# Multi-query attention with queries turned by DMA, and a reordered expert routing, in an eight-stage kernel on one core

**Profile.** How to read it: one execution, slowest core, us unless ns; L and a number is a source line. 1 busy time by engine, 2 the same in 40 slices (tenths; PEclk the granted TensorE clock), 3 DMA queues, 4 the chain that set the end, 5 groups by cost and what they waited for, 6 DMA issues and landing times. The chain is left out here.

```text
span 2791.4 us, 41723 instructions
## 1 busy us (share of the span) xinstructions
PE 2320.7 (83%) x15744; PEld 1134.9 (41%) x15744; DVE 1989.0 (71%) x3793; ACT 1532.9 (55%) x2071; POOL 876.0 (31%) x942
## 2 busy tenths in 40 slices
PE   6887579999999999778754992999999999964695
PEld 2232334344344444356553770222223222254474
DVE  7999857578677777655683226999999999577232
ACT  6776365656556555343431321588888888752231
POOL 4666311011011011020154542571533601135444
PEclk8999789999999999989866995899999999976898
DMA  3000000000000000000202312303122131021323
GB/s 110 0 0 1 20 1 1 1 1 1 1 1 1 1 1 1 3 4 1 79 32 60 106 59 81 65 13 65 25 43 43 30 60 16 9 91 36 88 91 126
DMA packets 167336, 95.32 MB, mean 34 GB/s; under 512 B 111457, under 2 KB 151649, under 8 KB 167137
## 3 DMA queue, kind: packets, MB, share of 16 engines
q1 hardware_dynamic: 157920, 73.50, 10.8%
q0 software_dynamic: 9216, 19.15, 2.0%
HBM read 32.42 MB, written 35.03 MB: 24 GB/s over the span
## 5 line engine op out<-in xcount | busy, mean ns | idle before, releaser
L2653 DVE TENSOR_REDUCE full_mxh<-full_p 128x1 f32<-128x512 f32 x1024 | 623.1, 681 | 32.7 <-PE full_p L2744 32.4
L2588 ACT ACTIVATE full_PT<-full_p 128x1024 f32<-128x1024 f32 x512 | 524.1, 1024 | 131.7 <-PE full_p L2756 119.5
L2744 PE MATMUL full_p<-full_KT,full_QT 48*128 48x512 bf16 x1024 | 349.7, 395 | 20.4 <-issue 15.6
L1035 DVE TENSOR_TENSOR mqa_sums<-mqa_sums,mqa_pT 128x1024 f32<-128x1024 f32 x224 | 309.1, 1420 | 59.7 <-ACT mqa_pT L945 47.1
L2773 PE MATMUL full_pO<-full_PT,full_V 128*9 128x256 f32 x4096 | 317.5, 382 | 10.6 <-ACT full_OT L2570 7.7
L945 ACT ACTIVATE mqa_pT<-mqa_pS 128x1024 f32<-128x1024 f32 x224 | 220.9, 1024 | 178.8 <-PE mqa_pS L1200 134.8
L2756 PE MATMUL full_p<-full_QM,full_KT 64*128 64x512 bf16 x1024 | 310.1, 383 | 0.8 <-DVE full_mxh L2653 0.8
L1200 PE MATMUL mqa_pS<-mqa_qT,mqa_kT 128*128 128x512 f16 x1152 | 278.5, 380 | 0.0
L853 POOL TENSOR_TENSOR mqa_q<-mqa_qn,mqa_q 128x1024 f16<-128x1024 f32 x32 | 76.3, 2385 | 637.4 <-DVE mqa_q L1011 637.4
L1821 ACT ACTIVATE moe_QKV<-moe_ps 128x512 f32<-128x512 f32 (+1 forms) x192 | 99.1, 526 | 257.6 <-PE moe_ps L2184 256.1
L1218 PE MATMUL mqa_pO<-mqa_pT,mqa_kv 128*64 128x512 f32 x896 | 217.6, 607 | 0.0
(11 more groups left out here) (440 smaller groups left out, 3873.0 us busy)
## 6 DMA issues: line engine op xcount, KB each, us to landing
moe_rows<-rows_in SPq DMA_DIRECT2D x32, 264.0 KB, 4.7
moe_W<-in_moe_w SPq DMA_DIRECT2D x32, 256.0 KB, 3.1
parts<-zeros SPq DMA_DIRECT2D x32, 256.0 KB, 4.3
rows_in<-zeros SPq DMA_DIRECT2D x20, 264.0 KB, 5.1
moe_HA<-parts SPq DMA_DIRECT2D x8, 512.0 KB, 6.6
moe_odd<-parts SPq DMA_DIRECT2D x8, 512.0 KB, 7.3
parts<-moe_y,moe_place POOLq DMA_INDIRECT x160, 2.2
moe_rows<-rows_in SPq DMA_DIRECT2D x16, 132.0 KB, 4.7
```

Of the source, the lines that this page charges most:

```text
L1035: dve.tensor_tensor(total, total, exps(g, half), ALU.add).then_inc(s["summed"], 1)
L2588: act.activation(PT[:, j % 4, :], p2[:, 2 * (j % 2):2 * (j % 2) + 2, :].rearrange("p a c -> p (a c)"), ACT.Exp).then_inc(s["exped"], 1)
L2653: dve.tensor_reduce(mxh[:, u % 2, j // 2, 1 - j % 2, half:half + 1], bank_of(key), AX.X, ALU.max)\
L2744: pe.matmul(bank_of(key), QT[rows, b % 2, pr, bass.ts(qt, P)], KT[rows, b % 2, pr, bass.ts(half, 512)], start=True, stop=True).then_inc(s[ ...
```

**Old kernel.**

- median of 3 runs: 2796.73 us (2793.65 to 2797.88)
- the profiled execution's own time: 2793.16 us
- its span in the profile: 2791.4 us
- TensorE matmul busy: 2320.7 us (83%)
- VectorE busy: 1989.0 us (71%)
- ScalarE busy: 1532.9 us (55%)
- GpSimd busy: 876.0 us (31%)
- mean granted TensorE clock: 0.918 of full speed

**Task.**

```python
def _L0_attn_b_ref(x, g1, Wq, Wkv, Wout, g2):   # HEADS 16, DIM_HEAD 64, SCALE 16
    b, n, _ = x.shape
    xn = layernorm(x, g1)
    q = xn @ Wq.T
    kv = xn @ Wkv.T
    k, v = (kv[..., :DIM_HEAD], kv[..., DIM_HEAD:])
    q = q.reshape(b, n, HEADS, DIM_HEAD).transpose(0, 2, 1, 3)
    q = q * SCALE
    q, k = (l2norm(q), l2norm(k))
    srt = np.sqrt(SCALE).astype(np.float32)
    q, k = (q * srt, k * srt)
    sim = jnp.einsum('bhid,bjd->bhij', q, k)
    sim = jnp.where(causal_mask, max_neg, sim)
    attn = jax.nn.softmax(sim.astype(jnp.float32), axis=-1).astype(sim.dtype)
    out = jnp.einsum('bhij,bjd->bhid', attn, v)
    out = out.transpose(0, 2, 1, 3).reshape(b, n, HEADS * DIM_HEAD)
    return layernorm(out @ Wout.T, g2)

# expert block: attention over the leading axis (4 rows), then top-2 routing to 8 experts
    attn_out = jnp.einsum('bhst,tbhd->sbhd', attn, v).reshape(S, B, H)
    hidden_after_attn = hidden_states + attn_out @ proj_weight.T
    x = _ln(hidden_after_attn, ln2_weight, ln2_bias).reshape(-1, H)
    probs = jax.nn.softmax(x @ router_weight, axis=-1)
    top_p, top_i = jax.lax.top_k(probs, TOP_K)
...
    slot = jnp.where(keep, sorted_exp * cap + within, N_EXP * cap)
    padded_tokens = jnp.zeros((N_EXP * cap + 1, H), x.dtype).at[slot].set(x[tok_id])[:-1]
    exp_in = padded_tokens.reshape(N_EXP, cap, H)
    act = jax.nn.gelu(jnp.einsum('ech,ehf->ecf', exp_in, moe_w1), approximate=False)
    exp_out = jnp.einsum('ecf,efh->ech', act, moe_w2).reshape(N_EXP * cap, H)
    weighted = exp_out * padded_probs[:, None]
    moe = jnp.zeros((N, H), exp_out.dtype).at[padded_ids].add(weighted)
```

**Modification.** In the multi-query stage the T uses are gone from TensorE and ScalarE. SyncE instead issues two DMA transposes for each query tile, each for 8 heads, as soon as the tile is split. As the heads come out in the order in which they lie, ScalarE now stores the raw queries with even heads first. The squares of queries get two buffers. In the opening, keys and the first two query tiles share one chain of Newton steps, and the split of the keys comes behind the scaling of the first query tile. GpSimd's constants wait for the statistics chain, and TensorE waits for them only where they are read. In the expert stages GpSimd makes all three products of the third row (r = 2), ScalarE's exponentials of that row come later, the slots of row 1 come ahead of the products of row 3, a memset goes, and the last expert's first outputs are made before its last hidden chunk.

```diff
--- before.py
+++ after.py
@@ -709,12 +709,13 @@
         ksq = sb("ksq", [P, BTILES, DH])
-        kss, krs, ktmp = (sb(n, [P, BTILES]) for n in ("kss", "krs", "ktmp"))
         k2 = sb("k2", [P, BTILES, 2, 2, DH], F16)
         kT = sb("kT", [P, 2, 2, SEQ], F16)
-        qraw, qsq, qn = sb("qraw", [P, NQ, NH, DH]), sb("qsq", [P, NH, DH]), sb("qn", [P, NH, DH])
+        qraw, qsq, qn = sb("qraw", [P, NQ, NH, DH]), sb("qsq", [P, 2, NH, DH]), sb("qn", [P, NH, DH])
         q2 = sb("q2", [P, 2, NH, 2, DH], F16)
-        qss, qrs, qtmp = (sb(n, [P, NQ * NH]) for n in ("qss", "qrs", "qtmp"))
+        ss, rs, rtmp = (sb(n, [P, BTILES + NQ * NH]) for n in ("ss", "rs", "rtmp"))
+        of_queries = lambda lo, hi: slice(BTILES + lo * NH, BTILES + hi * NH)
         qT = sb("qT", [P, NQ, NH, P], F16)
@@ -731,6 +732,7 @@
         s = dict(zip(names, map(sem, names)))
+        q_turned = [sem(f"q_turned{t}") for t in range(NQ)]
@@ -749,7 +751,7 @@
         opening += [("Q", 0, t, c) for t in range(4) for c in range(2)]
-        opening += [("K", 0, 0, 0), ("K", 0, 0, 1)] + [("T", 0, t, c) for t in range(2) for c in range(2)]
+        opening += [("K", 0, 0, 0), ("K", 0, 0, 1)]
         early, late = [[] for _ in range(ALL + 1)], [[] for _ in range(ALL + 1)]
@@ -767,16 +769,10 @@
             g = b * PAIRS
-            late[g + 8] += both("T", b, 4)
-            early[g + 10] += both("T", b, 5)
-            early[g + 13] += both("T", b, 6)
-            early[g + 18] += both("T", b, 7)
             if b == 0:
                 early[0] += both("Q", 0, 4)
-                early[1] += both("T", 0, 2)
                 late[1] = both("Q", 0, 5) + late[1]
                 late[2] += both("Q", 0, 6)
-                early[3] += both("T", 0, 3)
                 late[4] += both("Q", 0, 7)
@@ -786,8 +782,6 @@
                         (late if p in (13, 16, 18, 19, 22) else early)[g + p].append(("Q", b + 1, t, c))
-                for t in range(4):
-                    early[g + 32 + t] += both("T", b + 1, t)
         uses = opening + [u for g in range(ALL) for u in early[g] + late[g]] + closing
@@ -802,6 +796,9 @@
+        def wait_turned(eng, b, t):
+            eng.wait_ge(q_turned[t], 32 * (b + 1))
@@ -828,9 +825,18 @@
                 sp.dma_start(g2row[:], g2.rearrange("(o d) -> o d", o=1).to_broadcast([P, D])).then_inc(s["loaded"], 16)
+                for b, t in tiles:
+                    sp.wait_ge(s["q_split"], tile_of[b, t] + 1)
+                    if b > 0:
+                        sp.wait_ge(s["s_made"], 2 * last_pair[b - 1, t] + 2)
+                    for c in range(2):
+                        heads = slice(HB * c, HB * c + HB)
+                        sp.dma_start_transpose(qT[:, t, heads, :], q2[:, t % 2, heads].rearrange("p h c d -> p (h c d)"))\
+                          .then_inc(q_turned[t], 16)
...
             def _(pool):
+                pool.wait_ge(s["chain"], STATS)
                 pool.memset(below[:], 0.0).then_inc(s["ones_made"], 1)
@@ -912,15 +918,14 @@
                             act.wait_ge(s["q_scaled"], n - NQ + 1)
-                        if n > 0 and c == 0:
-                            act.wait_ge(s["q_summed"], n)
+                        if n > 1 and c == 0:
+                            act.wait_ge(s["q_summed"], n - 1)
                         heads = slice(HB * c, HB * c + HB)
-                        act.activation(qraw[:, t, heads, :].rearrange("p h d -> p (h d)"), bank, ACT.Copy)
-                        act.activation(qsq[:, heads, :].rearrange("p h d -> p (h d)"), bank, ACT.Square)\
-                           .then_inc(s["px_act"], 1)
-                    else:
-                        act.activation(qT[:, t, HB * c:HB * c + HB, :].rearrange("p h q -> p (h q)"), bank.bitcast(F16),
-                                       ACT.Copy).then_inc(s["px_act"], 1)
+                        by_parity = lambda v: v.rearrange("p (r i) d -> p i r d", r=2)
+                        pairs_of = bank.rearrange("p (i r d) -> p i r d", r=2, d=DH)
+                        act.activation(by_parity(qraw[:, t, heads, :]), pairs_of, ACT.Copy)
+                        act.activation(by_parity(qsq[:, t % 2, heads, :]), pairs_of, ACT.Square).then_inc(s["px_act"], 1)
@@ -972,18 +977,20 @@
-                def keys_scale(b):
+                def keys_sums(b):
                     k = kv[:, b % 2, :, 0:DH]
...
                     step(dve.tensor_tensor(ksq[:], k, k, ALU.mult))
-                    step(dve.tensor_reduce(kss[:], ksq[:], AX.X, ALU.add))
-                    step(dve.tensor_scalar(kss[:], kss[:], 1e-24, None, ALU.max))
-                    newton_rsqrt(dve, step, krs[:], kss[:], ktmp[:])
-                    step(dve.tensor_scalar(krs[:], krs[:], UNIT, None, ALU.mult))
+                    step(dve.tensor_reduce(ss[:, 0:BTILES], ksq[:], AX.X, ALU.add))
+                    step(dve.tensor_scalar(ss[:, 0:BTILES], ss[:, 0:BTILES], 1e-24, None, ALU.max))
+                def unit_scales(c):
+                    newton_rsqrt(dve, step, rs[:, c], ss[:, c], rtmp[:, c])
+                    step(dve.tensor_scalar(rs[:, c], rs[:, c], UNIT, None, ALU.mult))
...
                     step(dve.tensor_tensor(ksq[:], kv[:, b % 2, :, 0:DH],
-                                           krs[:].rearrange("p (t o) -> p t o", o=1).to_broadcast([P, BTILES, DH]), ALU.mult))
+                                           rs[:, 0:BTILES].rearrange("p (t o) -> p t o", o=1).to_broadcast([P, BTILES, DH]), ALU.mult))
                     dve.tensor_copy(k2[:, :, 0, 0, :], ksq[:])
@@ -991,22 +998,24 @@
                     wait_taken(dve, ("Q", b, t, 1))
-                    dve.tensor_reduce(qss[:, bass.ts(t, NH)], qsq[:], AX.X, ALU.add).then_inc(s["q_summed"], 1)
+                    dve.tensor_reduce(ss[:, of_queries(t, t + 1)], qsq[:, t % 2], AX.X, ALU.add).then_inc(s["q_summed"], 1)
+                def query_limits(b, lo, hi):
+                    c = of_queries(lo, hi)
+                    dve.wait_ge(s["q_summed"], tile_of[b, hi - 1] + 1)
+                    step(dve.tensor_scalar(ss[:, c], ss[:, c], 1e-24 / 256, None, ALU.max))
                 def query_norms(b, lo, hi):
-                    c = slice(lo * NH, hi * NH)
-                    dve.wait_ge(s["q_summed"], tile_of[b, hi - 1] + 1)
-                    step(dve.tensor_scalar(qss[:, c], qss[:, c], 1e-24 / 256, None, ALU.max))
-                    newton_rsqrt(dve, step, qrs[:, c], qss[:, c], qtmp[:, c])
-                    step(dve.tensor_scalar(qrs[:, c], qrs[:, c], UNIT, None, ALU.mult))
+                    query_limits(b, lo, hi)
+                    unit_scales(of_queries(lo, hi))
...
                     if n > 1:
-                        wait_made(dve, ("T",) + tiles[n - 2] + (1,))
-                    r = qrs[:, bass.ts(t, NH)].rearrange("p (h o) -> p h o", o=1).to_broadcast([P, NH, DH])
+                        wait_turned(dve, *tiles[n - 2])
+                    r = rs[:, of_queries(t, t + 1)].rearrange("p (h o) -> p h o", o=1).to_broadcast([P, NH, DH])
                     step(dve.tensor_tensor(qn[:], qraw[:, t], r, ALU.mult))
@@ -1078,12 +1087,14 @@
                 step(dve.tensor_reduce(less_mid[:], marks[:], AX.X, ALU.add))
-                keys_scale(0)
-                keys_split(0)
+                keys_sums(0)
                 query_sums(0, 0)
                 query_sums(0, 1)
-                query_norms(0, 0, 2)
+                query_limits(0, 0, 2)
+                unit_scales(slice(0, of_queries(0, 2).stop))
                 query_scale(0, 0)
+                keys_split(0)
                 query_scale(0, 1)
@@ -1099,7 +1110,8 @@
                         if p == 13:
-                            keys_scale(b + 1)
+                            keys_sums(b + 1)
+                            unit_scales(slice(0, BTILES))
                         if p == 14:
@@ -1136,8 +1148,6 @@
             def _(pe):
-                pe.wait_ge(s["ones_made"], 10)
-
@@ -1162,13 +1172,8 @@
                                                identh[:])
-                    elif kind == "T":
-                        pe.wait_ge(s["q_split"], tile_of[b, t] + 1)
-                        for j in range(HB):
-                            at = j // 2 + 4 * (j % 2)
-                            ins = pe.transpose(bank.bitcast(F16)[:, bass.ts(at, P)],
-                                               q2[:, t % 2, HB * c + j].rearrange("p c d -> p (c d)"), identh[:])
                     elif kind == "S":
+                        pe.wait_ge(s["ones_made"], 10)
                         done = sum(2 * q for x, q in units[:units.index((b, t)) + 1])
@@ -1191,7 +1196,7 @@
                     if kt == 0 and half == 0:
-                        wait_taken(pe, ("T", b, qt, 1))
+                        wait_turned(pe, b, qt)
                         wait_taken(pe, ("K", b, 0, 1))
@@ -1201,6 +1206,7 @@
                     if kt == qt:
+                        pe.wait_ge(s["ones_made"], 4)
```

(28 more changed lines are left out.)

**Estimate beforehand.** The prediction took TensorE to set the pace in the multi-query stage. Turns 33, opening 9 and expert stages 8 us summed to 50 us off 2796.7, so 2747 us, range 2730 to 2765, with chance 0.93 of faster.

**Outcome.** Run time went down by 0.95%.

| | before | after |
|---|---|---|
| median of 4 runs | 2796.34 us (2793.65 to 2797.88) | 2769.57 us (2768.43 to 2771.2) |
| the profiled execution's own time | 2793.16 us | 2771.2 us |
| its span | 2791.4 us | 2769.5 us |
| mean granted TensorE clock | 0.918 | 0.914 |

The kernel is faster by 26.8 us: ratio 0.9905, 95% interval 0.9891 to 0.9919. The forecast was 2747 us, in a range from 2730 to 2765.

The account below looks back on a forecast made before the run.

Parts of the forecast that it names:

- the forecast's 50 us: Whole kernel: 33 us from the loop's turns, 9 from the opening, 8 from the expert stages, off 2796.7 us.
- Turns in the loop: Multi-query stage: 16 transposes per query tile leave TensorE, 30 tiles at 1.1 us, about 33 us off the path.
- TensorE sets the pace in the whole stage: Multi-query stage: TensorE's slices at nine tenths or more from the sixth on; nothing says the transposes filled a wait.
- the forecast allowed: First scores: of about 10 us gained in the opening, 9 counted, as TensorE then warms up on scores.
- Opening: Multi-query stage's start: split about 7 us earlier, first scores near 372 instead of 382.45; 9 us counted.
- the shared Newton chain: Opening: one Newton chain shared saves about 2.4 us before the split.
- the later split of the keys: Opening: the keys' split goes behind the first scaling, some 2.7 us.
- the dropped wait: Opening: the second tile's sums lose their wait of 2.20 us.
- the forecast's gain of 3 us: Opening, split to first scores: split ends near 365.5; with the pair of DMA transposes, scores start near 372.
- Expert stages: Two products of 1.22 us leave VectorE for GpSimd; with earlier slots and shorter tail, 4 us per stage, 8 in all.
- The strongest way to slower: Multi-query stage: query tiles arrive late, VectorE and TensorE wait some 2 us in each of 32; kernel at 2812 us.
- The other half of it: Expert stages, same slower case: GpSimd's products delay the sends, part of the 2812 us.

**Why the forecast missed, point by point.**

**The outcome.** The kernel became faster by 26.8 us (2796.34 to 2769.57), and the main cause is that the queries are turned by DMA instead of by TensorE: with that alone the kernel took 18.4 us less (2775.57 against 2793.94). The new opening adds about 8 us and the experts' tails 2.5, both by the trace alone, and the new routing takes 8 to 9 back. That adds up to 20 to 21 us, near the 21.9 us by which the two traced executions differ; these lie 3.2 us below and 1.6 us above their medians, which makes up the rest of the 26.8. The direction was right; 2747 us was too low by 22.6, and the range up to 2765 didn't reach the result. By the traces, of the forecast's 50 us the loop gave 13.7 less than counted and the expert stages 14.9 less, and the opening 2.0 more.

**Turns in the loop: right in kind, sized wrong.** The forecast took 1.10 us for each of 30 groups of sixteen transposes, 33 us, from the time that one group held the weight path. The loop from the first to the last scores gained 19.3 us (778.4 to 759.2). Two steps failed: that a group is worth its busy time, and that TensorE sets the pace in the whole stage, so that no group fills a wait. (The page before has its nines from the seventh slice on, not from the sixth as the forecast read; the sum doesn't use it.)
- A busy time of overlapping matmuls isn't what they add to the schedule. Taken from start to start, a pair with a group in it became 0.89 us shorter (5.54 to 4.65 us). That makes 30 groups worth 26.7 us. The 18 groups away from the borders gave 15.1 us together, one of them nothing, as TensorE then waited 0.85 us for VectorE's running sums.
- Twelve of the groups lay at the three borders between batches, where VectorE normalizes and scales four query tiles of the next batch beside the running sums. There it worked for 36.3 us without a break in both kernels, and four groups gave 1.80 us instead of 3.56, by a shorter wait of VectorE behind that stretch (3.09 to 1.29 us). That VectorE sets the pace there is shown by a run: twelve copies of 0.7 us added to it at these places made the kernel 9.8 us slower (2769.57 to 2779.37). An average over the stage (VectorE 557 of 779 us busy before) hid it.
- The first pair took 1.4 us longer (3.93 to 5.34), 0.4 more than the forecast allowed: the new kernel's TensorE idled before the first scores, and its granted clock was 0.50 there, the 1.2 GHz level, which before it had left during the transposes.

**Opening: the sum right, the terms not.** The forecast had the first scores near 372 us and they came at 371.4. But the shared Newton chain, the later split of the keys and the dropped wait were to give 7 us up to the split, and gave 4.4 from the keys' squares to the split (16.0 to 11.6 us), since sums that had stood behind the keys' work now wait 1.73 and 1.01 us for ScalarE. What made it up was left out of the forecast: GpSimd's constants, made while VectorE ran the statistics chain at the stage's start, now wait for that chain. One step of it, with the constants beside it, before, and the same step after:

```profile
340.88 3.75 POOL L846 TENSOR_SCALAR_AFFINE_SELECT mqa_spread<-mqa_spread 128x512 bf16<-128x512 bf16 x6
341.01 0.57 DVE L57 SCALAR_TENSOR_TENSOR tmp<-rstd 128x32 f32<-128x32 f32 x1
```

```profile
340.77 0.19 DVE L57 SCALAR_TENSOR_TENSOR tmp<-rstd 128x32 f32<-128x32 f32 x1
```

Six such steps lasted 0.57 to 0.58 us, one beside each of the six selects by which GpSimd makes a constant's pattern, and the normalization starts 2.6 us earlier now. That the constants caused this is read from the overlap; no run moved them alone. From the split to the first scores the forecast's gain of 3 us came out as 4.4 (12.1 to 7.6 us).

**Expert stages: the wrong sign.** The forecast counted 8 us of gain, as two products of 1.22 us for each stage leave VectorE's chain for GpSimd, to be made there ahead of their use. That step failed. Routing, up to the last slots, lost 3.3 and 6.1 us in the two stages, and the experts' tails gave 1.3 and 1.2. The products are queries times keys of the attention over the rows. With two of the three put back on VectorE the kernel took 2761.51 us, 8.1 less than with all on GpSimd. Three mechanisms were missed: VectorE had made those products while it waited for the counts (TensorE's sums of how many tokens chose each expert, which the slots need), so it gained a wait of 4.00 us where 2.36 us of work had been; GpSimd's share of the values of row 1 moved behind 7.06 us of products, and TensorE, with the counts behind it in its order, waited 5.04 us for it; and the products held up short steps of the choice, 0.23 to 2.44 us and 0.22 to 1.62 us. The run shows the cost of the three together; each by itself is read from the traces. Earlier slots of row 1 were worth nothing: with them put back behind the products of row 3, the time stayed (2768.92).

The Trainium skill (SBUF — State Buffer, section "Who interferes with whom") says that a VectorE instruction with two inputs in SBUF contends with a GpSimd instruction that reads SBUF, while one with a single input outside the two-port modes doesn't. The trace agrees: in the new kernel's second expert stage, under GpSimd's multiplication from 2462.00 us on (values of row 1), the one-input reduce kept its 0.22 us, and the two-input compare behind it took 1.62.

**The strongest way to slower** was late query tiles at each turn. It didn't happen: the scores waited for the DMA 1.9 us in all, in two places, and VectorE never waited for a turned buffer. The other half of it, GpSimd's products holding up the sends, came true in part: the slots of row 0, for which the first sends wait, came 4.0 and 5.6 us later in their stages.

**What to carry to other kernels.**

Price what leaves a busy engine from start to start of the work around it, not by the busy time of its row, and look for the stretches in which another engine runs without a break: there part of the saving was lost here, 1.76 of 3.56 us. Before work moves to an idle engine, list what stands behind it in that engine's order and who waits for that, what the first engine did with the time otherwise, and which short steps of the first engine fall under the moved work. Turning operands by DMA paid here, where nearly every tile is split some pairs ahead of its use.

**What was not expected of the hardware.**

A VectorE step on 64 columns lasted 2.44 us instead of 0.23 under a GpSimd product of 2.38 us, and ended within 0.1 us of it. Even GpSimd's small constants, in the stage's start, went with Newton steps of 0.57 us instead of 0.19: beside its selects, which read and write a tile, each step ended within 0.04 us of one of them, while beside its memsets, which only write, two-input steps of the same chain kept 0.19 to 0.22 us. At a border TensorE's granted clock fell, to 0.95 in the mean of the stretch, and the output matmuls behind a wait of 1.86 us took 3.17 instead of 2.02 us. Before, then after:

```profile
759.20 2.02 PE L1188 MATMUL mqa_pX<-mqa_Wout,mqa_oT 128*128 128x128 f32 x16 [1.86 <-DVE mqa_oT L1052]
```

```profile
738.65 3.17 PE L1193 MATMUL mqa_pX<-mqa_Wout,mqa_oT 128*128 128x128 f32 x16 [1.86 <-DVE mqa_oT L1061]
```

The wait was the same before, where the clock stayed at 1.00, so the wait alone doesn't explain the fall, and its cause stays open. The stretch was no longer for it, since VectorE set its length.
